# A graph layer with layer norm on one core: 82 split chunks in place of 68, a second copy of the split supports, other dates for the kept loads

## The chip, the cores and the metric

The kernel runs on one core of one Trainium2 chip. A core has a matrix engine (TensorE, PE in the rows), a vector engine (VectorE, DVE), a scalar engine (ScalarE, ACT), GpSimd (POOL) and SyncE (SP), which here issues all transfers. Each works through its own list of instructions in order and waits on semaphores for the others. The metric is the time of the device in microseconds (us).

## The reference

With 8192 nodes, 128 features and a dense float32 matrix `adj` of 256 MB:

```python
degree = jnp.sum(adj, axis=1)
d_is = degree ** (-0.5)
normalized_adj = d_is[:, None] * adj * d_is[None, :]
support = x @ weight
out = normalized_adj @ support
x = _layernorm(x + out, axis=-1)
```

The degree of a row is needed before the row's support can be scaled. So `adj` is needed twice: for the sums of its rows and for the product.

## The kernel before

`adj` is cut into 16 x 16 blocks of 512 x 512 (1 MB in float32, "a chunk"). The kernel runs 16 steps, k = 0 to 15. Step k multiplies the scaled support of row block k with all 16 chunks of column block k, in an order `ROWS[k]`; a chunk's place in it is `pos`, and (k, pos) names one chunk of work below. The product of a chunk goes to one of two rotating PSUM banks (`prod`), and DVE adds it to `out_acc` (the function `fold`); for the six row blocks in `RESIDENT` it stays in a PSUM bank of its own through all steps. In step 15 each finished chunk is transposed on PE (`turn`), and DVE (`residual`), POOL and ACT do the layer norm and SP stores it.

A chunk is multiplied in one of two ways. `multiply` takes it as float32: four calls with 512 columns, which the trace shows as eight matmuls. `multiply_split` takes it in two halves: ACT copies a half to a rounded high part (`split_high`, into one of ten slots `hi`), DVE subtracts it and leaves the low part in place of the chunk (`split_low`), and PE does six matmuls a half: high times high, low support times high, high support times low. `SPLITS` says how many chunks of a step are split, and `SPLIT_AT` at which places. The support of the step is split too, into `s_hi` (ACT) and `s_lo` (DVE).

The slots `hi` lie where other buffers lay earlier: `hi0` to `hi3` on the row sums of rows 0 to 7 (two rows a slot), `hi4` to `hi7` on the buffers for natural pieces, `hi8` and `hi9` on the row sums of rows 8 to 11. `HALVES_FROM` is the first step that may use each, and `wait_half_used` the wait before its first use.

Sums of rows come two ways. For blocks that pass through SBUF in the transposed layout anyway, DVE adds them (`sum_chunk`: one pair sum, one quad sum, one addition to the row's sum). For a far block the kernel loads pieces in the natural layout, which ACT sums (`sum_far_piece`). At pos 13 of step k (`PREPARE_AT`), PE makes the support of row block k+1 and sums the row parts across partitions; then DVE (`finish_degree`), POOL (the power) and ACT (`scale_support`) make the scaled support of step k+1.

Loads are of these kinds: `stream` chunks in a ring of 7 slots, `kept` chunks in 8 slots that serve for the row's sum and two to four steps' products, `extra` chunks of row 0 that are only summed, `piece` (natural, 512 KB or 256 KB), `xt`, `x` and the stores. SP issues them in one order, `LOADS`, sorted by `due()`. Kept chunk (r, j) is due at `KEPT_DUE + KEPT_STEP * (j - r)` places into step r - 1. SP waits before each load until its slot is free, and what is behind it in the list waits too. Before the four `x` loads in step 14 it waits for the chunk (14, 3) (`idle_after`).

What DVE and ACT do in which order is planned when the program is built: `plan()` is a list scheduler with a duration for each task, a rank and the dependences, and its two orders `VECTOR` and `SCALAR` are what the engines run.

Of the kernel before, what the change touches and what calls it, by code (L numbers as in the profile page):

```python
# [6 lines left out]
F32 = mybir.dt.float32  # L7
F32R = mybir.dt.float32r
ALU = mybir.AluOpType
ACT = mybir.ActivationFunctionType  # L10
AX_X = mybir.AxisListType.X

P = 128
N = 8192
F = 128
B = 4
C = B * P
S = N // C
H = 2
# [4 lines left out]
NATURAL = 4  # L24
FAR_W = 2
STREAM_LEAD = 3
KEPT_DUE, KEPT_STEP = 6, 0.5
PIECE_DUE, PIECE_STEP = 12, 0.5
TAIL = 2
PREPARE_AT = S - 1 - TAIL  # L30

EXTRA = 6
RESIDENT = (3, 7, 11, 13, 14, 15)
ROTATING = 2
RESULTS = 4
XG = 4

FIRST_SPLIT = 7
SPLITS = {7: 4, 8: 8, 9: 7, 10: 8, 11: 7, 12: 8, 13: 12, 14: 11, 15: 3}
SPLIT_AT = {k: [2 + 12 * n // count for n in range(count)] for k, count in SPLITS.items()}  # L40
HALVES_FROM = [FIRST_SPLIT] * 4 + [12] * 4 + [11] * 2


def near(r):
# [126 lines left out]


HALF_AT = half_places()
HALF_FREED = [("parts", 7)] * 4 + [("degree", 12)] * 4 + [("parts", 11)] * 2
FOLDS = [(k, pos) for k in range(S) for pos in range(S) if not is_resident(k, pos)]
FOLD_AT = {fold: n for n, fold in enumerate(FOLDS)}
BANK_USES = [("support", 0), ("parts", 0)]
# [10 lines left out]
def plan():  # L188
# [3 lines left out]
    def task(name, engine, time, deps=(), rank=0.0, seen=0.15):  # L192
        tasks[name] = (engine, time, [dep for dep in deps if dep is not None], rank, seen)
        return name
# [63 lines left out]
    for k in range(S):  # L258
        for pos in range(S):
            load = ("stream", k, pos) if pos >= CACHED[k] else ("kept", ROWS[k][pos], k)  # L260
            begin = [load, ("scale", k)]
            if not is_resident(k, pos):
                begin += bank_free("fold", k, pos)
            at = 16.0 * k + pos
            if is_split(k, pos):
                for h in range(H):
                    _, slot, used = HALF_AT[k, pos, h]
                    freed = [("half", *used)] if used else [HALF_FREED[slot]]
                    high, low = ("high", k, pos, h), ("low", k, pos, h)
                    task(high, "ACT", 1.06, [load] + freed + highs[-1:], at - 2 + h * 0.1)  # L270
                    summed = [("pair", *load)] if ("pair", *load) in tasks else []
                    task(low, "DVE", 1.25, [high] + lows[-1:] + summed, at - 1.2 + h * 0.1)
                    highs.append(high)
                    lows.append(low)
                    pe.append(task(("half", k, pos, h), "PE", 1.365, begin + [("low", k, pos, h)]))
                    if h == 0 and pos == SPLIT_AT[k][0]:
                        small = [("half", k - 1, SPLIT_AT[k - 1][-1], H - 1)] if k > FIRST_SPLIT else []
                        task(("small", k), "DVE", 0.65, [("scale", k)] + small, at - 2)
                        tasks["half", k, pos, h][2].append(("small", k))
                done = ("half", k, pos, H - 1)  # L280
            else:
                done = pe.append(task(("chunk", k, pos), "PE", 3.47, begin)) or ("chunk", k, pos)
            task(("free", *load), "none", 0.0, [done] + ([("pair", *load)] if ("pair", *load) in tasks
                                                        else []), 0, 0.0)
            if not is_resident(k, pos):
                staged = [("turn", pos - 2)] if k == LAST and pos >= 2 else []
                task(("fold", k, pos), "DVE", 0.7, [done] + staged, at + 0.8)
            if k == LAST:
                if is_resident(k, pos):
                    task(("copy", pos), "ACT", 0.65, [done] + ([("turn", pos - 2)] if pos >= 2 else []),  # L290
                         at)
                if pos >= 1:
                    turn(pos - 1)
                task(("ln", pos), "DVE", 2.5, [("turn", pos), ("x", pos // B)] +
                     ([("norm", pos - 2)] if pos >= 2 else []), at + 2.5)
                stored = [("store", pos - RESULTS)] if pos >= RESULTS else []
                task(("root", pos), "POOL", 1.0, [("ln", pos)])
                task(("shift", pos), "DVE", 0.2, [("root", pos)], at + 2.6)
                task(("norm", pos), "ACT", 1.7, [("shift", pos)] + stored, at + 3)
            if pos == PREPARE_AT and k < LAST:  # L300
                prepare(k + 1)
# [75 lines left out]
def gnn_layernorm(nc, adj_t, adj_n, x_t, x_n, weight, out):  # L377
    with ExitStack() as ctx:
        def sb(name, shape, kind=F32):
            return ctx.enter_context(nc.sbuf_tensor(name, shape, kind))  # L380
# [15 lines left out]
        quad_sum = sb("quad_sum", [P, C])  # L396
        row_parts = sb("row_parts", [P, C])
        scaled = sb("scaled", [P, 2, B, F])
        s_hi = sb("s_hi", [P, B, F], F32R)
        s_lo = sb("s_lo", [P, B, F], F32R)  # L400
        xt = sb("xt", [P, C])
        w_sb = sb("w_sb", [P, F])
        ident = sb("ident", [P, P])
# [87 lines left out]
        def multiplied(k, pos):  # L491
            return S * k + pos + 1
# [11 lines left out]
        def lo_in(k, pos):  # L504

            if pos < CACHED[k]:
                return cache_lo[:, KEPT_AT[ROWS[k][pos], k][0], :, :]
            return stream_lo[:, RING_AT["stream", k, pos] % RING, :, :]

        def wait_half_used(engine, k, pos, h):  # L510

            _, at, before = HALF_AT[k, pos, h]
            if before is None:
                if at < 4:
                    engine.wait_ge(row_parts_ready, 8)
                elif at < 8:
                    engine.wait_ge(natural_summed, len(PIECES))
                else:
                    engine.wait_ge(row_parts_ready, 12)
            elif before[2] == H - 1:  # L520
                engine.wait_ge(chunk_multiplied, multiplied(before[0], before[1]))
            else:
                engine.wait_ge(half_multiplied, HALF_AT[before][0] // H + 1)
# [91 lines left out]
        def _(act):  # L615
# [11 lines left out]
            def scale_support(r):  # L627
                act.wait_ge(support_ready, r + 1)
                act.wait_ge(d_is_ready, r + 1)
                if r >= 2:  # L630
                    act.wait_ge(chunk_multiplied, multiplied(r - 2, S - 1))
                for b in range(B):
                    nc.scalar.activation(scaled[:, r % 2, b, :], support(r)[:, b, :], ACT.Copy,  # L633
                                         scale=d_is[:, r, b:b + 1]).then_inc(scaled_ready, 1)
                if not SPLITS.get(r):
                    return
                if r > FIRST_SPLIT:

                    act.wait_ge(chunk_multiplied, multiplied(r - 1, SPLIT_AT[r - 1][-1]))
                act.wait_ge(scaled_ready, B * (r + 1))  # L640
                nc.scalar.activation(s_hi[:, :, :], scaled[:, r % 2, :, :], ACT.Copy)\
                    .then_inc(s_hi_ready, 1)

            def split_high(k, pos, h):
# [39 lines left out]
        def _(pe):  # L684
# [51 lines left out]
            def multiply_split(k, pos, target, begin, end):  # L736
                for h in range(H):
                    z, at, _ = HALF_AT[k, pos, h]
                    if h == 0 and pos == SPLIT_AT[k][0]:
                        pe.wait_ge(s_lo_ready, k - FIRST_SPLIT + 1)  # L740
                    pe.wait_ge(lo_ready, z + 1)
                    if h == H - 1 and k == LAST and pos >= 1:
                        turn(pos - 1)
                    for c in range(H):
                        b = h * H + c
                        nc.tensor.matmul(target, s_hi[:, b, :], hi[at][:, c, :],  # L746
                                         start=begin and b == 0, stop=False)
                        nc.tensor.matmul(target, s_lo[:, b, :], hi[at][:, c, :],  # L748
                                         start=False, stop=False)
                        ins = nc.tensor.matmul(target, s_hi[:, b, :], lo_in(k, pos)[:, b, :],  # L750
                                               start=False, stop=end and b == B - 1)
                    ins.then_inc(half_multiplied if h < H - 1 else chunk_multiplied, 1)

# [21 lines left out]
        def _(dve):  # L775
# [64 lines left out]

            def split_low_support(k):
                dve.wait_ge(s_hi_ready, k - FIRST_SPLIT + 1)
                if k > FIRST_SPLIT:

                    dve.wait_ge(chunk_multiplied, multiplied(k - 1, SPLIT_AT[k - 1][-1]))
                nc.vector.tensor_tensor(s_lo[:, :, :], scaled[:, k % 2, :, :],
                                        s_hi[:, :, :].bitcast(F32), ALU.subtract)\
                    .then_inc(s_lo_ready, 1)

            def split_low(k, pos, h):  # L850
# [97 lines left out]
```

## Time and profile before

| | us |
|---|---|
| median of three runs | 997.85 (997.16 to 998.27) |
| the profiled execution | 996.82 |
| its span from the first to the last instruction | 994.9 |
| PE busy | 891.2 (90%) |
| DVE busy | 735.9 (74%) |
| ACT busy | 379.5 (38%) |
| DMA engines' share, mean | 92.6% |

The shares are averages over stages that differ. The transfers run at full rate in the first half (1.02 of the DMA engines' share in the windows of the first steps) and less in the second; PE waits in the first half and hardly in the second.

### The profile page before, as it was taken

How to read it: one execution, taken by the hardware profiler on the slowest of the kernel's cores; microseconds unless marked ns; L12 is line 12 of the kernel's file. 1: busy time of each engine (PE TensorE's matmuls, PEld its weight loads, DVE VectorE, ACT ScalarE, POOL GpSimd, SP SyncE). 2: the span in 40 equal slices, each digit the busy share in tenths (PEclk: the TensorE clock that was granted, in tenths of full speed). 3: DMA queues.
4: the chain of work that ended last, by engine and by line, in shares of the span. 5: the costliest groups of instructions: out<-in, count | busy, mean ns of one | idle time of the engine just before them, and what ended most of it. 6: DMA issues, size and time to landing. Idle time of an engine off the chain costs nothing. (4 is left out here: it accounts for less than half of the span.)

```text
span 994.9 us, 8830 instructions
## 1 busy us (share of the span) xinstructions
PE 891.2 (90%) x2640; PEld 476.6 (48%) x2640; DVE 735.9 (74%) x1073; ACT 379.5 (38%) x648; POOL 43.1 (4%) x40
## 2 busy tenths in 40 slices
PE   0097897898997999999999999999999999999995
PEld 0043343343443444444454565656565666767552
DVE  4565577687775867849598898989896996966586
ACT  3442432423334232240435253443423554633354
POOL 0000000000000000000000000000000000000132
PEclk9999898998999999999999999999999999999998
DMA  9999999999999999999999999899889787859672
GB/s 364 417 413 418 415 413 416 418 413 416 415 417 415 416 416 416 417 416 411 416 375 406 367 407 404 340 409 376 357 321 374 304 327 299 346 217 422 247 273 77
DMA packets 69599, 370.80 MB, mean 373 GB/s; under 512 B 7728, under 2 KB 7856, under 8 KB 35504
## 3 DMA queue, kind: packets, MB, share of 16 engines
q1 hardware_dynamic: 69552, 370.24, 92.6%
q8 instruction: 21, 0.34, 0.1%
q14 instruction: 26, 0.21, 0.1%
HBM read 366.02 MB, written 4.19 MB: 372 GB/s over the span
## 5 line engine op out<-in xcount | busy, mean ns | idle before, releaser
L732 PE MATMUL prod<-stream,scaled 128*128 128x512 f32 x704 | 317.2, 599 | 16.4 <-DMA stream<-adj_t 16.4
L623 ACT ACTIVATE natural<-natural 128x1024 f32<-128x1024 f32 (+1 forms) x184 | 172.2, 936 | 354.3 <-DMA natural<-adj_n 349.3
L732 PE MATMUL resident<-stream,scaled 128*128 128x512 f32 x496 | 229.3, 609 | 24.3 <-DMA stream<-adj_t 24.3
L732 PEld LDWEIGHTS prod<-stream,scaled 128*128 128x128 f32 x704 | 133.4, 192 | 175.9 <-issue 169.4
L809 DVE TENSOR_TENSOR pair_sum<-stream 128x1024 f32<-128x1024 f32 x126 | 154.0, 1222 | 70.5 <-DMA stream<-adj_t 68.0
L648 ACT ACTIVATE hi<-stream 128x1024 fp32r<-128x1024 f32 x110 | 113.1, 1054 | 154.5 <-DMA stream<-adj_t 71.4
L732 PEld LDWEIGHTS resident<-stream,scaled 128*128 128x128 f32 x496 | 93.7, 194 | 141.0 <-issue 104.5
L838 DVE TENSOR_TENSOR out_acc<-prod,out_acc 128x512 f32<-128x512 f32 x140 | 96.0, 687 | 74.3 <-PE prod L732 61.5
L856 DVE TENSOR_TENSOR stream_lo<-stream,hi 128x1024 fp32r<-128x1024 f32 x110 | 131.7, 1218 | 20.5 <-ACT hi L648 20.4
L817 DVE TENSOR_TENSOR quad_sum<-pair_sum 128x512 f32<-128x512 f32 x161 | 111.5, 693 | 17.6 <-DVE row_acc_mid L789 0.9
L732 PE MATMUL prod<-cache,scaled 128*128 128x512 f32 x200 | 89.9, 601 | 3.6 <-ACT scaled L633 3.6
L746 PE MATMUL prod<-hi,s_hi 128*128 128x512 f32 x188 | 83.5, 444 | 3.8 <-DVE out_acc L838 3.5
L748 PE MATMUL prod<-hi,s_lo 128*128 128x512 f32 x188 | 74.4, 395 | 0.0
L809 DVE TENSOR_TENSOR pair_sum<-cache 128x1024 f32<-128x1024 f32 x51 | 62.2, 1220 | 16.2 <-DMA cache<-adj_t 15.7
L732 PEld LDWEIGHTS prod<-cache,scaled 128*128 128x128 f32 x200 | 38.6, 193 | 51.9 <-issue 47.5
L603 POOL TENSOR_TENSOR d_is<-degree,minus_half 128x4 f32<-128x4 f32 x16 | 24.3, 1518 | 891.6 <-DVE degree L870 749.2
L750 PE MATMUL prod<-stream_lo,s_hi 128*128 128x512 f32 x156 | 60.9, 390 | 0.0
L710 PE MATMUL prod<-ones,row_parts 128*128 128x1 f32 x128 | 16.1, 247 | 40.0 <-DVE row_parts L789 40.0
L732 PE MATMUL resident<-cache,scaled 128*128 128x512 f32 x104 | 46.6, 592 | 0.0
L633 ACT ACTIVATE scaled<-prod,d_is 128x128 f32<-128x128 f32 x64 | 18.3, 368 | 69.9 <-issue 61.2
L746 PEld LDWEIGHTS prod<-hi,s_hi 128*128 128x128 f32 x188 | 35.3, 188 | 19.0 <-issue 5.5
L748 PEld LDWEIGHTS prod<-hi,s_lo 128*128 128x128 f32 x188 | 35.3, 188 | 11.6 <-issue 5.0
(53 smaller groups left out, 624.2 us busy)
## 6 DMA issues: line engine op xcount, KB each, us to landing
stream<-adj_t SPq DMA_DIRECT2D x211, 1024.0 KB, 11.2
natural<-adj_n SPq DMA_DIRECT2D x132, 512.0 KB, 9.6
cache<-adj_t SPq DMA_DIRECT2D x51, 1024.0 KB, 10.2
natural<-adj_n SPq DMA_DIRECT2D x52, 256.0 KB, 11.1
xt<-x_t SPq DMA_DIRECT2D x16, 256.0 KB, 10.8
cache<-x_n SPq DMA_DIRECT2D x4, 1024.0 KB, 10.7
out<-cache SPq DMA_DIRECT2D x16, 256.0 KB, 3.3
w_sb<-weight SPq DMA_DIRECT2D x1, 64.0 KB, 2.0
```

Of the source, the lines that this page charges most:

```text
L603: nc.gpsimd.tensor_tensor(d_is[:, r, :], degree[:, :], minus_half[:, :], ALU.pow)\
L623: nc.scalar.activation(piece, piece, ACT.Copy, accum_out=far_parts[:, b, n // B:n // B + 1])\
L633: nc.scalar.activation(scaled[:, r % 2, b, :], support(r)[:, b, :], ACT.Copy, scale=d_is[:, r, b:b + 1]).then_inc(scaled_ready, 1)
L648: nc.scalar.activation(hi[HALF_AT[k, pos, h][1]][:, :, :], chunk[:, h * H:h * H + H, :], ACT.Copy).then_inc(hi_ready, 1)
L732: ins = nc.tensor.matmul(target, scaled[:, k % 2, b, :], chunk[:, b, :], start=begin and b == 0, stop=end and b == B - 1)
L746: nc.tensor.matmul(target, s_hi[:, b, :], hi[at][:, c, :], start=begin and b == 0, stop=False)
L748: nc.tensor.matmul(target, s_lo[:, b, :], hi[at][:, c, :], start=False, stop=False)
L750: ins = nc.tensor.matmul(target, s_hi[:, b, :], lo_in(k, pos)[:, b, :], start=False, stop=end and b == B - 1)
L809: nc.vector.tensor_tensor(pair_sum[:, :, :], chunk[:, 0:2, :], chunk[:, 2:4, :], ALU.add).then_inc(pair_done, 1)
L817: nc.vector.tensor_tensor(row_acc(r) if first else quad_sum[:, :], pair_sum[:, 0, :], pair_sum[:, 1, :], ALU.add).then_inc(quad_done, 1)
L838: ins = nc.vector.tensor_tensor(target, prod[:, bank, :], acc, ALU.add)
L856: nc.vector.tensor_tensor(lo_in(k, pos)[:, h * H:h * H + H, :], chunk[:, h * H:h * H + H, :], hi[at][:, :, :].bitcast(F32), ALU.subtract)\
```

## The change

- Splits start at step 5 and not at step 7, and there are 82 and not 68. Per step from 5 to 15: 2, 4, 5, 6, 8, 7, 10, 9, 12, 14, 5, in place of 0, 0, 4, 8, 7, 8, 7, 8, 12, 11, 3. They are spread over places 2 to 15 of a step, not 2 to 13.
- `s_hi` and `s_lo` get two copies, used in turn by step, and the waits for the step before are gone.
- `hi0` to `hi3` are free from steps 1, 3, 5 and 7 on (all from 7 before), `hi8` from 9 (11 before).
- Kept loads are due 1.25 places apart and not 0.5.
- Row 0 has 7 extra chunks and not 6, and its natural pieces are 12 of 512 KB in place of 12 of 512 KB and 4 of 256 KB.
- `dynamic_dma_scratch_size=1024` is given to the program.

```diff
-KEPT_DUE, KEPT_STEP = 6, 0.5
+KEPT_DUE, KEPT_STEP = 6, 1.25
-EXTRA = 6
+EXTRA = 7
-FIRST_SPLIT = 7
-SPLITS = {7: 4, 8: 8, 9: 7, 10: 8, 11: 7, 12: 8, 13: 12, 14: 11, 15: 3}
-SPLIT_AT = {k: [2 + 12 * n // count for n in range(count)] for k, count in SPLITS.items()}
-HALVES_FROM = [FIRST_SPLIT] * 4 + [12] * 4 + [11] * 2
+FIRST_SPLIT = 5
+SPLITS = {5: 2, 6: 4, 7: 5, 8: 6, 9: 8, 10: 7, 11: 10, 12: 9, 13: 12, 14: 14, 15: 5}
+SPLIT_AT = {k: [2 + 14 * n // count for n in range(count)] for k, count in SPLITS.items()}
+HALVES_FROM = [1, 3, 5, 7, 12, 12, 12, 12, 9, 11]
+NATURAL_HALVES = range(4, 8)
...
-HALF_FREED = [("parts", 7)] * 4 + [("degree", 12)] * 4 + [("parts", 11)] * 2
+HALF_FREED = [("parts", 1), ("parts", 3), ("parts", 5), ("parts", 7)] + [("degree", 12)] * 4 + [("parts", 9), ("parts", 11)]
...
-                        small = [("half", k - 1, SPLIT_AT[k - 1][-1], H - 1)] if k > FIRST_SPLIT else []
-                        task(("small", k), "DVE", 0.65, [("scale", k)] + small, at - 2)
+                        task(("small", k), "DVE", 0.65, [("scale", k)], at - 2)
...
-        s_hi = sb("s_hi", [P, B, F], F32R)
-        s_lo = sb("s_lo", [P, B, F], F32R)
+        s_hi = sb("s_hi", [P, 2, B, F], F32R)
+        s_lo = sb("s_lo", [P, 2, B, F], F32R)
...
-                if at < 4:
-                    engine.wait_ge(row_parts_ready, 8)
-                elif at < 8:
+                if at in NATURAL_HALVES:
                     engine.wait_ge(natural_summed, len(PIECES))
                 else:
-                    engine.wait_ge(row_parts_ready, 12)
+                    engine.wait_ge(row_parts_ready, HALVES_FROM[at] + 1)
...
-                if r > FIRST_SPLIT:
-
-                    act.wait_ge(chunk_multiplied, multiplied(r - 1, SPLIT_AT[r - 1][-1]))
...
-                if k > FIRST_SPLIT:
-
-                    dve.wait_ge(chunk_multiplied, multiplied(k - 1, SPLIT_AT[k - 1][-1]))
```

The planner gives DVE another order in many places. One is the end of step 14 on DVE. Before, from the fold of (14, 10) to the degree of row 15 (`out_acc<-prod` is a fold, `stream_lo` or `cache_lo` a low half, the four rows from `pair_sum` to `row_parts` the sum of chunk (14, 13)):

```order
L838 TENSOR_TENSOR out_acc<-prod,out_acc 128x512
L856 TENSOR_TENSOR stream_lo<-stream,hi5 128x1024
L838 TENSOR_TENSOR out_acc<-prod,out_acc 128x512
L856 TENSOR_TENSOR cache_lo<-cache,hi6 128x1024
L809 TENSOR_TENSOR pair_sum<-stream 128x1024
L789 TENSOR_TENSOR row_acc_new<-row_acc_new,quad_sum 128x512
L817 TENSOR_TENSOR quad_sum<-pair_sum 128x512
L789 TENSOR_TENSOR row_parts<-row_acc_new,quad_sum 128x512
L838 TENSOR_TENSOR out_acc<-prod,out_acc 128x512
```

The same stretch of DVE in the changed kernel, whose lines have other numbers:

```order
L835 TENSOR_TENSOR out_acc<-prod,out_acc 128x512
L850 TENSOR_TENSOR stream_lo<-stream,hi7 128x1024
L835 TENSOR_TENSOR out_acc<-prod,out_acc 128x512
L806 TENSOR_TENSOR pair_sum<-stream 128x1024
L786 TENSOR_TENSOR row_acc_new<-row_acc_new,quad_sum 128x512
L814 TENSOR_TENSOR quad_sum<-pair_sum 128x512
L786 TENSOR_TENSOR row_parts<-row_acc_new,quad_sum 128x512
L850 TENSOR_TENSOR stream_lo<-stream,hi1 128x1024
L835 TENSOR_TENSOR out_acc<-prod,out_acc 128x512
L850 TENSOR_TENSOR stream_lo<-stream,hi2 128x1024
```

The chunk (14, 13) is now split: its low halves (`hi1`, `hi2`) stand behind the four operations of its own sum, where only a fold stood. The low half for step 15 that stood ahead of the sum has moved behind.

SP's list in step 6, from the load of (6, 9) on, before (`cache` is a kept chunk of row 7, `natural` a piece, `stream` a ring chunk):

```order
L546 DMA stream<-adj_t 128x2048 x7
L553 DMA cache<-adj_t 128x2048
L560 DMA natural<-adj_n 128x512
L553 DMA cache<-adj_t 128x2048
L560 DMA natural<-adj_n 128x512
L546 DMA stream<-adj_t 128x2048
L553 DMA cache<-adj_t 128x2048
L560 DMA natural<-adj_n 128x512
L553 DMA cache<-adj_t 128x2048
L560 DMA natural<-adj_n 128x512
L546 DMA stream<-adj_t 128x2048
```

And in the changed kernel:

```order
L546 DMA stream<-adj_t 128x2048 x7
L553 DMA cache<-adj_t 128x2048
L560 DMA natural<-adj_n 128x512 x2
L546 DMA stream<-adj_t 128x2048
L560 DMA natural<-adj_n 128x512
L553 DMA cache<-adj_t 128x2048
L560 DMA natural<-adj_n 128x512
L546 DMA stream<-adj_t 128x2048
L560 DMA natural<-adj_n 128x1024
L535 DMA xt<-x_t 128x512
L553 DMA cache<-adj_t 128x2048
```

The four kept chunks stood ahead of the chunk (6, 11); now two do, and the others stand ahead of (6, 12) and (6, 13). What has been loaded by the end of the step is the same.

## Rows read from the trace of the kernel before

**Rows 1.** PE's waits in the whole span: total, times, longest (us).
```profile
PE prod L710 <- DVE row_parts L789: 40.0, 1, 40.0
PE resident L732 <- DMA stream<-adj_t: 24.3, 14, 5.2
PE prod L732 <- DMA stream<-adj_t: 16.4, 6, 4.7
PE prod L746 <- DVE out_acc L838: 3.5, 3, 2.4
PE resident L746 <- DVE stream_lo L856: 0.4, 1, 0.4
```

**Rows 2.** PE in order of time: start, duration, [idle before <- releaser].
```profile
101.34 4.59 PE L732 MATMUL prod<-stream,scaled 128*128 128x512 f32 x5 [4.65 <-DMA stream<-adj_t]
...
444.73 2.84 PE L732 MATMUL resident<-stream,scaled 128*128 128x512 f32 x6 [1.12 <-DMA stream<-adj_t]
...
496.33 1.05 PE L704 MATMUL prod<-w_sb,xt 128*128 128x128 f32 x8
...
543.62 0.50 PE L746 MATMUL prod<-hi,s_hi 128*128 128x512 f32 x1 [2.43 <-DVE out_acc L838]
...
553.37 1.05 PE L704 MATMUL prod<-w_sb,xt 128*128 128x128 f32 x8
...
910.84 1.45 PE L732 MATMUL resident<-stream,scaled 128*128 128x512 f32 x3
```

**Rows 3.** Windows, one a step (5, 6, 7, 8, 9, 11, 14), then late step 15.
```profile
388.60:448.00 59.40, 57.21 (x145) 25.91 (x144) 39.41 (x52) 17.69 (x36) 1.01 (x1) 1.00 1.02 415
448.00:504.80 56.80, 56.80 (x146) 26.14 (x145) 41.93 (x55) 15.40 (x31) 1.92 (x1) 1.00 1.02 415
504.80:561.80 57.00, 54.57 (x161) 28.85 (x160) 50.18 (x63) 23.96 (x40) 1.93 (x1) 1.00 0.98 395
561.80:615.10 53.30, 52.17 (x177) 31.69 (x176) 47.73 (x58) 24.91 (x37) 1.92 (x1) 1.00 0.96 388
615.10:667.30 52.20, 52.20 (x174) 31.06 (x172) 47.32 (x57) 22.27 (x34) 1.92 (x1) 1.00 0.94 376
719.40:771.70 52.30, 52.30 (x174) 31.27 (x173) 39.45 (x48) 17.20 (x27) 1.92 (x1) 1.00 0.88 345
873.10:922.70 49.60, 49.60 (x189) 34.10 (x188) 32.01 (x36) 16.07 (x19) 1.01 (x1) 1.00 0.80 329
938.00:986.00 48.00, 45.61 (x155) 24.08 (x153) 38.58 (x188) 24.93 (x57) 14.05 (x12) 1.00 0.58 203
```

**Rows 4.** The chain of waits: a float32 chunk, then the starts of two split halves.
```profile
618.97 3.43 PE prod L732 x8
622.40 0.24 PE resident L746
...
623.79 0.24 PE resident L746
```

**Rows 5.** Groups by shape: busy us, mean ns of one, idle before.
```profile
L856 DVE TENSOR_TENSOR stream_lo<-stream,hi 128x1024 fp32r<-128x1024 f32 x110 | 131.7, 1218 | 20.5 <-ACT hi L648 20.4
L641 ACT ACTIVATE s_hi<-scaled 128x512 fp32r<-128x512 f32 x9 | 5.7, 631 | 0.8
```

**Rows 6.** DVE in order of time: a load of step 6, then around (14, 13).
```profile
498.29 1.23 DVE L809 TENSOR_TENSOR pair_sum<-stream 128x1024 f32<-128x1024 f32 x1 [1.97 <-DMA stream<-adj_t]
...
910.13 1.22 DVE L809 TENSOR_TENSOR pair_sum<-stream 128x1024 f32<-128x1024 f32 x1
...
912.78 0.69 DVE L789 TENSOR_TENSOR row_parts<-row_acc_new,quad_sum 128x512 f32<-128x512 f32 x1
```

**Rows 7.** ACT: the high halves of (14, 12), which waited for its load.
```profile
904.43 2.01 ACT L648 ACTIVATE hi<-stream 128x1024 fp32r<-128x1024 f32 x2 [3.63 <-DMA stream<-adj_t]
```

**Rows 8.** PE alone in windows around its second wait in step 0: busy, granted clock, DMA.
```profile
101.00:106.00 5.00, 4.66 (x6) 0.52 1.02 413
106.00:116.00 10.00, 8.06 (x19) 1.00 1.02 414
```

More of the change, by code:

```diff
@@ L636, in scale_support @@
                     return
-                if r > FIRST_SPLIT:
-                    act.wait_ge(chunk_multiplied, multiplied(r - 1, SPLIT_AT[r - 1][-1]))
                 act.wait_ge(scaled_ready, B * (r + 1))
-                nc.scalar.activation(s_hi[:, :, :], scaled[:, r % 2, :, :], ACT.Copy)\
+                nc.scalar.activation(s_hi[:, r % 2, :, :], scaled[:, r % 2, :, :], ACT.Copy)\
                     .then_inc(s_hi_ready, 1)
@@ L745, in multiply_split @@
                         b = h * H + c
-                        nc.tensor.matmul(target, s_hi[:, b, :], hi[at][:, c, :],
+                        nc.tensor.matmul(target, s_hi[:, k % 2, b, :], hi[at][:, c, :],
                                          start=begin and b == 0, stop=False)
-                        nc.tensor.matmul(target, s_lo[:, b, :], hi[at][:, c, :],
+                        nc.tensor.matmul(target, s_lo[:, k % 2, b, :], hi[at][:, c, :],
                                          start=False, stop=False)
-                        ins = nc.tensor.matmul(target, s_hi[:, b, :], lo_in(k, pos)[:, b, :],
+                        ins = nc.tensor.matmul(target, s_hi[:, k % 2, b, :], lo_in(k, pos)[:, b, :],
                                                start=False, stop=end and b == B - 1)
@@ L842, in split_low_support @@
                 dve.wait_ge(s_hi_ready, k - FIRST_SPLIT + 1)
-                if k > FIRST_SPLIT:
-                    dve.wait_ge(chunk_multiplied, multiplied(k - 1, SPLIT_AT[k - 1][-1]))
-                nc.vector.tensor_tensor(s_lo[:, :, :], scaled[:, k % 2, :, :],
-                                        s_hi[:, :, :].bitcast(F32), ALU.subtract)\
+                nc.vector.tensor_tensor(s_lo[:, k % 2, :, :], scaled[:, k % 2, :, :],
+                                        s_hi[:, k % 2, :, :].bitcast(F32), ALU.subtract)\
                     .then_inc(s_lo_ready, 1)
@@ L940 @@
     }
-    nc = bacc.Bacc("TRN2", target_bir_lowering=False, num_devices=1)
+    nc = bacc.Bacc("TRN2", target_bir_lowering=False, num_devices=1, dynamic_dma_scratch_size=1024)
     aps = {name: nc.dram_tensor(name, a.shape, F32, kind="ExternalInput").ap()
```

## The prediction

> **What bounds the kernel now.** I read the list of waits first, since busy shares here are means over stages. PE stands idle in its waits on DMA 20 times, 40.7 us together, and once 40.0 us at the start; all its waits on DVE after that are a few us [rows 1]. In PE's timeline the last wait on a load ends at 444.73, in step 5, at its chunk (5, 15); after it the longest is the 2.43 us before 543.62, put down to a fold [rows 2]. The windows by step say the same: in step 5 PE has 57.21 busy of 59.40 and the DMA engines are full (1.02, 415 GB/s); from step 8 on PE is busy all but 1 us of each step while the DMA share falls from 0.96 to 0.80 [rows 3]. So there are two regimes: up to 444.73 the transfers set the pace, from there on PE's work does, with DVE at 80 to 90% beside it. PE time saved before 444.73 is returned as a longer wait on DMA; saved after it, it counts unless something new is late.
>
> **The price of a split.** In the chain a float32 chunk takes 3.43 us (618.97 to 622.40) and a split half 1.39 us (622.40 to 623.79), so a split chunk 2.78 and each split saves PE 0.65 us [rows 4]. It costs DVE two low halves of 1.22 us = 2.44 [rows 5] and ACT about 2.0 us for its pair of high halves [rows 7].
>
> **Part by part.**
>
> Splits of step 5 (2, at pos 2 and 9): both lie ahead of the wait that ends at 444.73. The megabytes ahead of the load of (5, 15) are the same in both orders (172.75 by counting the list), and the DMA engines are full, so PE still starts (5, 15) at 444.7. Worth 0.
>
> Splits from step 6 on: 80 in place of 68, so 12 x 0.65 = 7.8 us less PE work. Does DMA allow it? The load of (6, 15) landed at 498.29, where DVE's sum stopped waiting for it [rows 6], and PE began that chunk at 496.33 + 1.7 for support and parts + 3.43 for (6, 14) = 501.5 [rows 2]: 3.2 us to spare, against 4 x 0.65 = 2.6 saved by then. To (7, 15) the list has 21.25 MB more, 22.3e6 bytes at the 416 GB/s of full engines = 53.6 us, so it can land at 551.9; PE began it at 553.37 + 1.7 + 3.43 = 558.5. 6.6 to spare, against 9 - 4 = 5 splits = 3.3, and 5.7 with the 2.43 us wait regained. Later steps move less per step at shares of 0.96 and below [rows 3]. The bound by transfers comes close in steps 6 and 7 and doesn't bind.
>
> The tail of step 14: three more splits there (pos 13, 14, 15), worth -1.95, and included above. But (14, 13) is loaded late. SP holds the x loads until (14, 3) is done, and 8.25 MB stand from there to this load. (14, 12) landed at 904.43, where ACT's wait ended [rows 7]; two loads of 1 MB follow to (14, 13), 5.0 us, so it lands near 909.4. PE began it at 910.84 [rows 2]. As float32 it needs nothing but the load. As a split it needs the low half, and DVE's order has the chunk's whole sum ahead of that: from the pair sum at 910.13 to the end of the row parts at 913.47 are 3.34 us [rows 6]. The low half for step 15 that stood ahead moves away, so the sum starts at 909.45 and ends at 912.8, the low half at 914.0. PE, ready at 910.84, waits 3.15 us; the fold and the second low half add 0.35. Both load and PE hang on (14, 3), and all places 4 to 12 were split before and are now, so a gain made earlier shifts both alike and leaves this wait. Cost +3.5. What follows has room: between the row parts and step 15 PE has 7.3 us of other work, and of the chain to the scaled support POOL's power took 1.01 us in this step [rows 3].
>
> Other DVE and ACT waits: the ones from 444.73 to step 14 sum to 3.9 [rows 1]. The kept loads spread from 3 sums in a row to one every one or two chunks, which should shorten the 2.43 us (the fold of (7, 9) stood behind three kept sums). Against it, DVE gets 12 x 2.44 = 29 us more work in the same steps: step 9 goes from 47.3 busy in 52.2 to 49.8 in 51.6, step 11 from 39.5 in 52.3 to 46.8 in 50.4, step 6 from 41.9 to 51.7 in 54.2 [rows 3]. The bounds are -3.9 (all gone) and +4 (as much again); since the fullest steps before (7 and 8, near 90%) had all of these waits and more steps will now be as full, but they cost just 1 to 2 us a step, I take -0.5.
>
> Second copy of `s_hi` and `s_lo`: the removed waits stood in front of the `s_hi` copy, and ACT's idle before those nine is 0.8 us in all [rows 5]. Alone it gives 0; it lets splits sit at pos 14 and 15. Start: row 0 has one more sum on DVE (2.6 us) and 4 fewer small pieces on ACT; the 40.0 us wait ends with the last load either way, and the same megabytes come. Bounds -0.5 to +0.5, taken 0. Later kept loads in steps 0 to 5: same bytes by each step's end, 0. Two more splits in step 15 are in the 7.8; DVE was 38.6 busy in 48 there [rows 3], so one or two more pairs of low halves fit.
>
> **Sum.** -7.8 + 3.5 - 0.5 = -4.8 us. The profiled execution took 996.82, so 992.0; the median shown is 1.0 above it, so 993.0.
>
> **A rule on the clock.** After the wait of 4.65 us that ended at 101.34 the granted clock in the window 101 to 106 was 0.52, the level of 1.2 GHz, and full again (2.4 GHz) from 106 on; after the 2.43 us at 543.62 it stayed 1.00 [rows 2, 3, 8]. The Trainium skill (TensorE: Matmul & The Clock Gate, "What's actually happening") says that the array's clock falls to 1.2 GHz when it has been idle and comes back only under sustained work; the trace agrees for the long wait and not for the short one. By that rule the new wait of 3.15 us could cost more than its length.
>
> **Rivals.**
>
> A, the bubble in step 14 is small or the other waits vanish. For it: 3.9 us of waits that the spread may remove [rows 1], and the sum in step 14 could start as soon as the load lands. Against: the order on DVE is fixed. Gain 7.8 + 1, time 989.
>
> B, the clock. The 3.15 us wait lies between one that dropped the clock and one that did not. If it drops, some 4.2 us of matmuls run at half rate (101.34 to 105.5) and 2.1 us are lost: 995.1.
>
> C, the transfers or the late loads bind. If DMA can't follow in steps 6 and 7 or splits late in a step wait for their loads in several steps (a split needs its chunk some 4 us before PE does, where it is summed first), the gain up to step 9, 4 splits = 2.6, and another 1.5 are lost: 997. That is no change.
>
> D, DVE becomes the bound: slower. Its place is steps 6, 9 and 11, where DVE comes to 93 to 97% of the step. Every fold that comes late holds a PSUM bank and so PE. Each extra split has 2.44 us on DVE and gives 0.65 back on PE; from a share of 0.27 of that work that PE has to wait for, there is no gain, and from 0.35 with the bubble it is slower than before. At 0.5, 14.6 - 7.8 + 3.5 = +10: 1008; at 0.35 about 1001.5. For it: the fold that already held PE 2.43 us in a step with DVE at 88%. Against it: DVE had 62.6 us idle in the six windows shown of steps 6 to 14, and step 8 at 90% lost only 1.1 us of PE [rows 3].
>
> **Chances.** The forecast 0.45 (990.5 to 994.5 its own range), A 0.2, B 0.12, C 0.13, D 0.1. Less than 0.2% (2.0 us) can't be told from no change here: below 995.85 faster, above 999.85 slower. Faster: the forecast, A and most of B, 0.73; the same: C, the rest of B and mild D, 0.18; slower: the rest of D, 0.09. The range: down to 988.5 (A with all waits gone would be 986, left out), up to 998.5, which takes in B and C and leaves most of D out.
>
> **What would show it.** In the profile after: the last wait of PE on a stream load still at about 444.7, a little longer waits before it in step 5; support matmuls of steps 7 and 8 (496.33 and 553.37 before) 2 to 3 and 3 to 5.5 us earlier; the wait at (14, 13), about 3 us, put down to `stream_lo`, and the granted clock behind it; DVE at 95% in step 9 with waits of PE on folds of less than 2 us a step. Wrong would be: waits on stream loads after 450 (C), waits on folds or low halves of over 8 us in sum without the one of step 14 (D), or no wait at (14, 13) (A).

## The result, and the profile after

| | us | ratio to the kernel before, 95% interval |
|---|---|---|
| kernel before | 998.06 (997.16 to 998.51) | |
| changed kernel | 992.34 (990.94 to 993.47) | 0.9943 (0.9926 to 0.9960) |
| changed kernel, measured again with its variants | 992.27 (991.59 to 993.29) | 0.9946 (0.9932 to 0.9960) |

The change makes the kernel 5.7 us faster; 993.0 had been forecast. The profiled execution was the slowest of its four (993.47, span 991.5); the second profile of the same kernel had 991.61 with a span of 989.6. Against the profile before (span 994.9) that is -3.4 and -5.3 us, so a reading of one profile is good to about 2 us here.

PE's waits in the changed kernel, whole span: total, times, longest (us). They answer to [rows 1]; the float32 chunks are now line 729, the split ones 743 to 747, the transposes 719.

```profile
PE prod L707 <- DVE row_parts L786: 39.6, 1, 39.6
PE prod L729 <- DMA stream<-adj_t: 23.5, 7, 4.6
PE resident L729 <- DMA stream<-adj_t: 14.0, 10, 2.5
PE resident L743 <- DVE stream_lo L850: 4.3, 3, 2.5
PE prod L743 <- DVE out_acc L835: 2.7, 2, 1.5
```

The waits on DMA come to 37.5 us (40.7 before) and those of split chunks on low halves and folds to 7.0 (3.9 before). PE in order of time, with the rows that answer to [rows 2]:

```profile
444.14 3.27 PE L729 MATMUL resident<-stream,scaled 128*128 128x512 f32 x7 [1.11 <-DMA stream<-adj_t]
...
493.17 1.05 PE L701 MATMUL prod<-w_sb,xt 128*128 128x128 f32 x8
...
545.03 0.50 PE L743 MATMUL resident<-hi,s_hi 128*128 128x512 f32 x1 [0.85 <-DVE stream_lo L850]
...
571.67 0.50 PE L743 MATMUL prod<-hi,s_hi 128*128 128x512 f32 x1 [1.50 <-DVE out_acc L835]
...
729.12 0.50 PE L743 MATMUL prod<-hi,s_hi 128*128 128x512 f32 x1 [1.21 <-DVE out_acc L835]
...
797.26 0.50 PE L743 MATMUL resident<-hi,s_hi 128*128 128x512 f32 x1 [0.98 <-DVE stream_lo L850]
...
908.31 0.50 PE L743 MATMUL resident<-hi,s_hi 128*128 128x512 f32 x1 [2.49 <-DVE stream_lo L850]
...
911.55 0.72 PE L701 MATMUL prod<-w_sb,xt 128*128 128x128 f32 x5
...
924.95 0.66 PE L719 MATMUL resident<-ident,row_acc_new 128*128 128x128 f32 x4 [0.74 <-ACT row_acc_new L652]
```

The last wait on a load ends at 444.14, at (5, 15) again, 0.6 us earlier than before. The support of step 7 begins at 493.17 and not at 496.33: 2.6 us more gained in step 6, its four splits. The 2.43 us at (7, 11) are gone. New are 0.85, 1.50, 1.21 and 0.98 us in steps 7, 8, 11 and 12, and the 2.49 us at 908.31, which is (14, 13). The support of row 15 follows that chunk at 911.55, so the chunk itself took 3.24 us and not 2.78. Windows by step, to be held against [rows 3] (steps 5, 6, 8, 9, 11, 14):

```profile
388.60:447.50 58.90, 55.71 (x152) 27.12 (x151) 43.70 (x57) 22.19 (x41) 1.01 (x1) 1.00 1.01 411
447.50:501.50 54.00, 54.00 (x160) 28.75 (x159) 46.30 (x58) 21.44 (x37) 1.01 (x1) 1.00 1.00 406
556.50:611.00 54.50, 53.00 (x169) 30.39 (x168) 47.23 (x58) 22.42 (x35) 1.01 (x1) 1.00 0.94 382
611.00:663.00 52.00, 52.00 (x178) 32.13 (x177) 47.86 (x58) 25.07 (x38) 1.01 (x1) 1.00 0.96 390
715.00:767.00 52.00, 50.80 (x186) 33.33 (x185) 46.91 (x55) 23.05 (x33) 1.92 (x1) 1.00 0.89 354
868.00:919.50 51.50, 48.95 (x203) 36.55 (x202) 41.72 (x46) 23.98 (x27) 1.92 (x1) 1.00 0.81 335
```

Step 14's window is longer than before (51.50 for 49.60; it reaches some 0.6 us into step 15), though the step has three more splits. DVE there, around (14, 13), in order of time:

```profile
903.07 0.69 DVE L835 TENSOR_TENSOR out_acc<-prod,out_acc 128x512 f32<-128x512 f32 x1 [0.21 <-PE prod L747]
903.77 1.23 DVE L806 TENSOR_TENSOR pair_sum<-stream 128x1024 f32<-128x1024 f32 x1
904.92 0.69 DVE L786 TENSOR_TENSOR row_acc_new<-row_acc_new,quad_sum 128x512 f32<-128x512 f32 x1
905.71 0.69 DVE L814 TENSOR_TENSOR quad_sum<-pair_sum 128x512 f32<-128x512 f32 x1
906.43 0.69 DVE L786 TENSOR_TENSOR row_parts<-row_acc_new,quad_sum 128x512 f32<-128x512 f32 x1
907.04 1.22 DVE L850 TENSOR_TENSOR stream_lo<-stream,hi 128x1024 fp32r<-128x1024 f32 x1
```

The four operations of the chunk's sum take 3.35 us, then the low half comes, and at its end (908.26) PE starts.

### The profile page after: what moved, and what is told of

It reads as the page before. It is cut to its first block, busy times and chain, and to the rows that moved or that the text cites. A ratio compares the mean times of both kernels' runs of the same rounds, so it can differ in the third digit from the quotient of the medians.

```text
span 991.5 us, 9022 instructions
## 1 busy us (share of the span) xinstructions
PE 885.9 (89%) x2696; PEld 488.3 (49%) x2696; DVE 769.9 (78%) x1106; ACT 403.4 (41%) x670; POOL 38.5 (4%) x40
## 4 chain that ended last, share of the span: by engine, by line
DMA 47%; PE 44%; ACT 4%; DVE 3%; issue 2%; SPq 1%; POOL 0%; DVEq 0%; ACTq 0%
DMA natural<-adj_n 39%; PE prod L729 13%; PE resident L729 11%; DMA stream<-adj_t 7%; PE prod L743 4%; PE prod L745 4%; PE prod L747 4%; ACT natural L623 3%; PE resident L743 2%; PE resident L745 2%; PE resident L747 2%; PE prod L701 1%; DMA cache<-adj_t 1%; PE resident L719 1%; PE prod L707 1%
## 5 line engine op out<-in xcount | busy, mean ns | idle before, releaser
L729 PE MATMUL prod<-stream,scaled 128*128 128x512 f32 x632 | 291.6, 610 | 24.4 <-DMA stream<-adj_t 23.5
L645 ACT ACTIVATE hi<-stream 128x1024 fp32r<-128x1024 f32 x138 | 141.8, 1053 | 207.1 <-DMA stream<-adj_t 111.1
L729 PE MATMUL resident<-stream,scaled 128*128 128x512 f32 x456 | 208.2, 600 | 14.0 <-DMA stream<-adj_t 14.0
L729 PEld LDWEIGHTS prod<-stream,scaled 128*128 128x128 f32 x632 | 122.4, 196 | 171.7 <-issue 167.0
L850 DVE TENSOR_TENSOR stream_lo<-stream,hi 128x1024 fp32r<-128x1024 f32 x138 | 164.6, 1218 | 8.2 <-ACT hi L645 8.2
L729 PEld LDWEIGHTS resident<-stream,scaled 128*128 128x128 f32 x456 | 85.2, 191 | 116.2 <-issue 90.0
L743 PE MATMUL prod<-hi,s_hi 128*128 128x512 f32 x224 | 101.1, 451 | 2.7 <-DVE out_acc L835 2.7
L745 PE MATMUL prod<-hi,s_lo 128*128 128x512 f32 x224 | 88.6, 396 | 0.0
L747 PE MATMUL prod<-stream_lo,s_hi 128*128 128x512 f32 x192 | 75.1, 391 | 0.0
L743 PE MATMUL resident<-hi,s_hi 128*128 128x512 f32 x104 | 47.2, 454 | 4.5 <-DVE stream_lo L850 4.3
```

What stands on the lines that cost most here:

```text
L645: nc.scalar.activation(hi[HALF_AT[k, pos, h][1]][:, :, :], chunk[:, h * H:h * H + H, :], ACT.Copy).then_inc(hi_ready, 1)
L729: ins = nc.tensor.matmul(target, scaled[:, k % 2, b, :], chunk[:, b, :], start=begin and b == 0, stop=end and b == B - 1)
L743: nc.tensor.matmul(target, s_hi[:, k % 2, b, :], hi[at][:, c, :], start=begin and b == 0, stop=False)
L745: nc.tensor.matmul(target, s_lo[:, k % 2, b, :], hi[at][:, c, :], start=False, stop=False)
L747: ins = nc.tensor.matmul(target, s_hi[:, k % 2, b, :], lo_in(k, pos)[:, b, :], start=False, stop=end and b == B - 1)
L850: nc.vector.tensor_tensor(lo_in(k, pos)[:, h * H:h * H + H, :], chunk[:, h * H:h * H + H, :], hi[at][:, :, :].bitcast(F32), ALU.subtract)\
```

## The experiments

Each ran with its profile and beside the kernel before. "Changed" is 0.9946, measured with the first three variants on the same chip. The later ones ran on three other chips, so they are compared with the changed kernel by their ratios to the kernel before. How far PE is ahead of the kernel before at a given chunk was read from the starts of the chunks in the two traces.

**The changed kernel again.**

> The changed kernel as it is, beside the variants of it that share its chip. Both theories: about 0.994 of the kernel before (992 us), the wait of PE at (14, 13) again about 2.5 us, the last wait on a stream load at (5, 15) near 444 us.

0.9946. The waits of 0.95, 1.48, 0.98 and 2.4 us in steps 7, 8, 12 and 14 are there again; the 1.21 us in step 11 is not. So it belongs to that one execution.

**(14, 13) in float32.**

```diff
+SPLIT_AT[14].remove(13)
```

> The changed kernel, with (14, 13) multiplied as float32 again (13 splits in step 14, 81 in all). My theory: the wait of 2.5 us at (14, 13) is there because the chunk's sum stands between its load and its low half; as float32 the chunk needs only the load, which landed 4.6 us before PE began it (2.0 before it would have without the wait). The wait goes, the split's 0.65 us is lost: -1.8 us against the changed kernel. Rival: DVE is behind at that point anyway, and the wait moves to the split of (14, 14) or to step 15: 0 to +0.65 us.

988.92, ratio 0.9916 (0.9901 to 0.9932): 3.35 us less than the changed kernel, where I had expected 1.8. PE's waits from 900 on:

```profile
PE resident L720 <- DVE row_acc_new L836: 1.6, 2, 0.8
```

The wait on the low half is gone, and the rival (the wait moves) has fallen. By the traces, 2.0 us of the gain is there by (14, 15), as expected (-6.7 us against -4.7 for the repeat). The rest comes in step 15: the repeat waits 0.7 us for ACT's copy, which stands behind the scaling and the late high halves in ACT's list, and this kernel doesn't. A late chunk near the end cost its length and 1.3 us more behind it.

**The x loads two places later.**

```diff
-        out.insert(out.index(("stream", LAST - 1, S - TAIL - XG + g)), ("x", g))
+        out.insert(out.index(("stream", LAST - 1, S - XG + g)), ("x", g))
```

> The changed kernel, with the four x loads two places later in the list of loads (before (14, 12) to (14, 15) in place of (14, 10) to (14, 13)). (14, 13) then has two x loads ahead of it and not four, and lands some 5 us earlier against PE. My theory: the wait at (14, 13) goes and the split stays: -2.5 us against the changed kernel. Rival: what holds PE there is DVE's order and load, not the date of the load: the wait stays at 1.5 us or more, or an x load is now late for the first norm of step 15: 0 or slower.

990.96, ratio 0.9932 (0.9915 to 0.9949), 1.3 us less than the changed kernel; the intervals overlap. In the trace the wait at (14, 13) is gone with the split kept, as theory had it:

```profile
900.03 1.22 DVE L806 TENSOR_TENSOR pair_sum<-stream 128x1024 f32<-128x1024 f32 x1
...
903.29 1.22 DVE L850 TENSOR_TENSOR stream_lo<-stream,hi 128x1024 fp32r<-128x1024 f32 x1
```

The sum starts 3.7 us earlier than in the changed kernel. So the date of the load was the cause. The profiled span is 987.3, 2.3 under the repeat's, close to the 2.5 expected; the median shows half of it. The six executions of e2 fall into two groups: three with spans of 987.3 to 988.2 us, and three with 989.7 to 989.8, which is no better than the repeat (989.6 to 991.2). What the second group loses was not profiled.

**No splits in steps 5 and 6.**

```diff
-FIRST_SPLIT = 5
-SPLITS = {5: 2, 6: 4, 7: 5, 8: 6, 9: 8, 10: 7, 11: 10, 12: 9, 13: 12, 14: 14, 15: 5}
+FIRST_SPLIT = 7
+SPLITS = {7: 5, 8: 6, 9: 8, 10: 7, 11: 10, 12: 9, 13: 12, 14: 14, 15: 5}
```

> The changed kernel without the 2 splits of step 5 and the 4 of step 6 (76 in all, first in step 7). My theory: those of step 5 are worth nothing, as PE waits for the load of (5, 15) in any case, those of step 6 are worth 0.65 us each: +2.6 us against the changed kernel, all of it after 445 us. Rival 1: every split counts: +3.9 us. Rival 2: transfers bind in step 6 too (PE began (6, 15) just as it landed): 0 to +1 us.

999.02, ratio 1.0010 (1.0001 to 1.0020): 6.75 us more than the changed kernel, not 2.6. PE of this kernel, in order of time:

```profile
444.45 3.70 PE L729 MATMUL resident<-stream,scaled 128*128 128x512 f32 x8 [1.14 <-DMA stream<-adj_t]
...
496.23 1.05 PE L701 MATMUL prod<-w_sb,xt 128*128 128x128 f32 x8
...
518.87 6.11 PE L729 MATMUL prod<-stream,scaled 128*128 128x512 f32 x8 [4.17 <-DVE out_acc L835]
524.42 0.80 PE L743 MATMUL prod<-hi,s_hi 128*128 128x512 f32 x1
...
915.08 0.50 PE L743 MATMUL resident<-hi,s_hi 128*128 128x512 f32 x1 [2.39 <-DVE stream_lo L850]
...
919.54 0.69 PE L701 MATMUL prod<-w_sb,xt 128*128 128x128 f32 x4
```

(5, 15) begins at 444.45 without splits in step 5 and at 444.25 with them in the repeat: worth nothing, as forecast. The support of step 7 is 3.0 us later than in the repeat (493.27), 2.8 of it lost in step 6, whose four splits had been put at 2.6. So up to there the theory holds, and both rivals fall. The rest comes after. PE waited 4.17 us before (7, 3) for a fold, since DVE did three sums in a row ahead of the two folds (515.60 is the third pair sum); in the repeat a fold follows each such sum:

```profile
515.60 1.23 DVE L806 TENSOR_TENSOR pair_sum<-stream 128x1024 f32<-128x1024 f32 x1
...
518.14 1.28 DVE L835 TENSOR_TENSOR out_acc<-prod,out_acc 128x512 f32<-128x512 f32 x2
```

Then (7, 3) itself took 5.55 us (518.87 to 524.42) where a float32 chunk takes 3.43: PE's clock was at half. It fell once more behind the 2.39 us wait at (14, 13), and that chunk took 4.46 us (915.08 to 919.54) for the 3.24 of the changed kernel. The windows (the granted clock is the third number from the end):

```profile
519.00:524.00 5.00, 5.00 (x7) 2.09 (x8) 4.89 (x6) 1.33 (x4) 0.00 (x0) 0.52 0.02 5
...
915.00:920.00 5.00, 4.92 (x16) 3.66 (x17) 5.00 (x6) 3.90 (x5) 0.00 (x0) 0.66 1.01 421
```

So some 3.3 us of this kernel's loss in the profile is clock. That the planner's order doesn't fit the real times, and that this is why the sums stand together, is argued and not shown; it led to e9 and e11 below.

**The second copy alone.**

```diff
-        s_hi = sb("s_hi", [P, B, F], F32R)
+        s_hi = sb("s_hi", [P, 2, B, F], F32R)
...
-                    act.wait_ge(chunk_multiplied, multiplied(r - 1, SPLIT_AT[r - 1][-1]))
-                    dve.wait_ge(chunk_multiplied, multiplied(k - 1, SPLIT_AT[k - 1][-1]))
```

> The kernel before with the second copy of the split supports alone (and the smaller scratch that makes room for it), same 68 splits at the same places. My theory: the removed waits cost nothing before, since no split stood later than pos 13: 0 us against the kernel before (within 1 us). Rival: they held ACT or DVE at the start of steps: -1.5 us or more.

The second copy of `s_lo`, the smaller scratch and the planner's dependence go with it. 997.63, ratio 0.9992 (0.9981 to 1.0003): no change that can be told.

**The dates of the kept loads alone.**

```diff
-KEPT_DUE, KEPT_STEP = 6, 0.5
+KEPT_DUE, KEPT_STEP = 6, 1.25
```

> The kernel before with the kept loads due 1.25 places apart and not 0.5, nothing else. My theory: same bytes by each step's end, so nothing in steps 0 to 5; DVE's three kept sums in a row in step 7 are spread, so the wait of 2.43 us at (7, 11) shrinks: -1 to -2.4 us. Rival: the waits on folds only move: 0, or slower by some later loads.

999.15, ratio 1.0010 (1.0001 to 1.0018), 0.9 us more: the rival was right. The support of step 8 does begin 1.8 us earlier (551.56 for 553.37 in [rows 2]), so the 2.43 us wait shrank (to 0.57), but PE then waits elsewhere, 5.5 us on folds and low halves after 450 for 4.1 before:

```profile
574.17 3.70 PE L732 MATMUL prod<-stream,scaled 128*128 128x512 f32 x8 [1.34 <-DVE out_acc L838]
```

**The extra chunk alone.**

```diff
-EXTRA = 6
+EXTRA = 7
```

> The kernel before with 7 extra chunks of row 0 and not 6, nothing else. PE was 0.4 to 0.6 us earlier from step 0 on in the changed kernel, which I put down to this. Theory: -0.5 us, seen in the trace as (5, 15) beginning at about 444.1 and not 444.7; too small for the times. Rival: 0 in the trace as well, and the 0.6 us came from the order of the kept loads.

996.33, ratio 0.9984 (0.9973 to 0.9995), by the ratio 1.6 us less. (5, 15) begins at 444.07, 0.7 us earlier, and PE keeps that lead: theory right on the start, and its origin is this edit. Another 1.0 us is gained at (8, 12), where the planned order differs.

**Six splits in step 5.**

```diff
-SPLITS = {5: 2, 6: 4, 7: 5, 8: 6, 9: 8, 10: 7, 11: 10, 12: 9, 13: 12, 14: 14, 15: 5}
+SPLITS = {5: 6, 6: 4, 7: 5, 8: 6, 9: 8, 10: 7, 11: 10, 12: 9, 13: 12, 14: 14, 15: 5}
```

> The changed kernel with 6 splits in step 5 in place of 2 (86 in all). My theory: PE is 2.6 us earlier by pos 10 of step 5 and then waits 2.6 us longer for its loads, (5, 15) begins at 444.1 as before: 0 us against the changed kernel. Rival: splits count wherever they stand: -2.6 us. A second way to be wrong: DVE, 43.7 busy of 58.9 in step 5 and now 53.5, delays the row's sums: up to +2 us.

994.89, ratio 0.9968 (0.9957 to 0.9980), 2.2 us over the changed kernel by the ratios. They didn't gain, and step 5 lost, by waits on low halves, 1.78 us at 419.73 and 4.42 at 437.15 (its window 388.6 to 448 has DVE 51.88 busy of 59.40):

```profile
437.15 0.79 PE L743 MATMUL resident<-hi,s_hi 128*128 128x512 f32 x1 [4.42 <-DVE stream_lo L850]
...
442.43 1.44 PE L701 MATMUL prod<-w_sb,xt 128*128 128x128 f32 x8
```

The second, shown here, is (5, 13), whose load lands just as PE wants it (in the changed kernel PE waits for it). It is the fault of (14, 13) over again: a split of a chunk that is summed needs its load over 4 us before PE does. And the wait cost more than its length: the clock fell behind it, and (5, 13) took 5.28 us (437.15 to 442.43) in place of 2.78.

```profile
437.00:443.00 6.00, 5.85 (x15) 4.69 (x16) 5.89 (x8) 4.81 (x7) 0.00 (x0) 0.50 1.02 426
```

After this PE was 3.3 us behind the kernel before at (5, 15), though all loads had come. At (14, 13) this kernel too lost the clock behind its wait: 2.46 us, then a granted clock of 0.50 from 911 to 914.

**Six splits more.**

```diff
-SPLITS = {5: 2, 6: 4, 7: 5, 8: 6, 9: 8, 10: 7, 11: 10, 12: 9, 13: 12, 14: 14, 15: 5}
+SPLITS = {5: 2, 6: 4, 7: 5, 8: 8, 9: 10, 10: 7, 11: 12, 12: 9, 13: 12, 14: 14, 15: 5}
```

> The changed kernel with 6 splits more: 8 in step 8, 10 in step 9, 12 in step 11 (88 in all). Tests where DVE becomes the bound. DVE was 47.2 busy of 54.5 in step 8, 47.9 of 52.0 in step 9, 46.9 of 52.0 in step 11; each pair of low halves adds 2.3, so step 9 would need 52.5 of 50.7. My theory: PE saves 3.9 us of its own work and waits at least as much longer for folds and low halves: 0 to +4 us against the changed kernel. Rival: there is room left, since work can move between steps: -2 us or more.

1010.28, ratio 1.0123 (1.0107 to 1.0139): 18 us over the changed kernel, much more than expected. PE's waits from 450 to 930 in this kernel, with the one at (14, 13):

```profile
PE resident L743 <- DVE stream_lo L850: 14.8, 6, 4.4
PE prod L743 <- DVE stream_lo L850: 3.0, 6, 1.1
PE prod L729 <- DVE out_acc L835: 1.5, 1, 1.5
```

The waits of the repeat of the changed kernel, from 450 to 920:

```profile
PE resident L743 <- DVE stream_lo L850: 4.3, 3, 2.4
PE prod L743 <- DVE out_acc L835: 1.5, 1, 1.5
```

That is 13.5 us more, and 12.9 with step 15. DVE isn't simply full: in 561 to 615 it is busy 48.99 us of 54.00. The four longest waits, 4.41, 2.24, 3.32 and 3.75 us, are for low halves that stand in DVE's list behind the sum of a chunk whose load was still on its way, and DVE stood idle for those loads 1.95, 1.66, 2.90 and 1.27 us. The first and the third:

```profile
607.21 1.23 DVE L806 TENSOR_TENSOR pair_sum<-stream 128x1024 f32<-128x1024 f32 x1 [1.95 <-DMA stream<-adj_t]
...
772.05 1.23 DVE L806 TENSOR_TENSOR pair_sum<-stream 128x1024 f32<-128x1024 f32 x1 [2.90 <-DMA stream<-adj_t]
```

Behind the first, third and fourth of these waits the clock fell:

```profile
611.00:615.00 4.00, 3.98 (x9) 2.65 (x10) 3.90 (x5) 1.06 (x1) 0.00 (x0) 0.57 1.02 424
...
776.00:782.00 6.00, 5.78 (x10) 3.49 (x11) 5.22 (x6) 4.85 (x9) 1.03 (x1) 0.50 0.28 83
```

The window 925 to 929 reads as the first of these two (0.57). The clock not granted in the three (0.43 of 4 us, 0.50 of 6, 0.43 of 4) comes to some 6 us, an estimate of the cost. Whether other dates in the plan would undo this with 88 splits was not tried. So of the 18.5 us between the two profiled spans, 12.9 are waits and 6 clock, less 3.9 for the six splits; some 3 us are not accounted for.

**The splits and the second copy alone.**

```diff
-KEPT_DUE, KEPT_STEP = 6, 1.25
-EXTRA = 7
+KEPT_DUE, KEPT_STEP = 6, 0.5
+EXTRA = 6
```

> The changed kernel with the kept loads due 0.5 apart and 6 extra chunks, as before: the 82 splits, their slots and the second copy alone. My theory: the 12 splits that count carry the gain. The extra chunk alone was worth 1.6 us, the kept loads' dates alone cost 0.9: +0.5 to +1.5 us against the changed kernel. Rival: the splits need the later kept loads, since with three kept sums in a row DVE is late for the low halves late in the step: +3 us or more.

996.53, ratio 0.9979 (0.9968 to 0.9991): -2.1 us against the kernel before, +3.3 against the changed one. By the ratios the parts alone give -2.1 (this), -1.6 (extra chunk), +0.9 (dates of the kept loads), together -2.8; all at once they give -5.4. So the dates of the kept loads seem to cost alone and to pay beside the splits; each of the four numbers is good to 0.8 to 1.4 us, and the difference of 2.6 is not far above that. The size is the rival's, its place is not: the waits that the changed kernel doesn't have are a longer one for the fold at (8, 4), 1.85 us for 1.48, and one for ACT's scaling at the start of step 9.

```profile
572.47 0.50 PE L743 MATMUL prod<-hi,s_hi 128*128 128x512 f32 x1 [1.85 <-DVE out_acc L835]
...
615.57 7.10 PE L729 MATMUL prod<-cache,scaled 128*128 128x512 f32 x16 [0.96 <-ACT scaled L633]
```

Behind the 1.85 us the clock fell, which costs another 1.7 us (0.37 of 4.5); behind the repeat's 1.48 at the same chunk it stayed at 1.00.

```profile
572.50:577.00 4.50, 4.50 (x13) 3.58 (x14) 1.67 (x3) 1.06 (x1) 0.00 (x0) 0.63 0.79 331
```

**The planner with measured durations, on e1.**

```diff
-            events.append((now + size * 2.47, name, "moved"))
+            events.append((now + size * 2.52, name, "moved"))
...
-                    pe.append(task(("half", k, pos, h), "PE", 1.365, begin + [("low", k, pos, h)]))
+                    pe.append(task(("half", k, pos, h), "PE", 1.39, begin + [("low", k, pos, h)]))
...
-                done = pe.append(task(("chunk", k, pos), "PE", 3.47, begin)) or ("chunk", k, pos)
+                done = pe.append(task(("chunk", k, pos), "PE", 3.43, begin)) or ("chunk", k, pos)
```

> e1 (the changed kernel with (14, 13) in float32) with the planner's durations set to what the traces show: 2.52 us a megabyte in place of 2.47, 3.43 us a float32 chunk in place of 3.47, 1.39 us a split half in place of 1.365. Only orders on DVE and ACT change, for instance the fold of (8, 0) moves ahead of the sum of (8, 6). My theory: the waits left after 450 us (1.5 us at (8, 4), 1.0 at (12, 9), 0.9 at (7, 13), about 1 in step 11 in one run) are orders planned for other times than the real ones; most go: -2 to -3 us against e1. Rival: DVE is simply full there, and the waits move elsewhere: within 1 us of e1.

986.57, ratio 0.9884 (0.9866 to 0.9902): the fastest of all, 3.2 us under e1 and 6.2 under the changed kernel by the ratios. PE's waits from 450 to 925:

```profile
PE prod L730 <- DVE out_acc L836: 1.3, 1, 1.3
PE resident L744 <- DVE stream_lo L851: 0.9, 1, 0.9
```

3.5 us of waits in e1 became 2.2; the one at (8, 4) is gone. Those 1.3 us are what the traces show (spans 985.1 and 986.3); the 3.2 of the ratios come from two chips, and the medians themselves differ by 2.4.

**The same durations on the kernel before.** The edit is the same three lines.

```diff
-            events.append((now + size * 2.47, name, "moved"))
+            events.append((now + size * 2.52, name, "moved"))
```

> The kernel before, with nothing changed but the planner's three durations, as in e9 (2.52 us a megabyte, 3.43 a float32 chunk, 1.39 a split half). Theory 1: wrong durations cost as much before as after, since PE's waits on DVE after 445 us were 3.9 us in the profile: -2 to -3 us against the kernel before. Theory 2: the plan matters more the fuller DVE is (it was busy 395 us of 478 before and 416 of 475 after): within 1.5 us of the kernel before.

999.34, ratio 1.0013 (1.0003 to 1.0023): 1.3 us more. PE's waits from 450 to 985 there:

```profile
PE resident L746 <- DVE stream_lo L856: 2.6, 2, 2.4
PE prod L746 <- DVE stream_lo L856: 2.3, 2, 1.7
```

The waits on folds went and waits on low halves came. So true durations are not better by themselves. That they helped in e9 is measured; that they would help any schedule is refuted.

## Why the prediction was right

- **Two regimes, split at (5, 15).** Right. The last wait on a load ends at 444.14. Without the two splits of step 5 (e6) PE began (5, 15) within 0.2 us of the same time, and six splits (e5) brought nothing but new waits. "DVE at 80 to 90% beside it" was read too high for the end: by [rows 3] it was 75% in step 11 and 65% in step 14.
- **0.65 us a split from step 6 on.** Right where nothing else is in the way: step 6 gave 2.6 us for four, and e6 lost 2.8 there. Of the 7.8 us of the sum this is the carrying term.
- **Transfers in steps 6 and 7.** Right that they don't bind, and just so: the DMA share is 1.00 in step 6.
- **The wait at (14, 13).** Right in place, mechanism and releaser; the wait was 2.49 (2.4 in the repeat) for 3.15, since the sum, which begins as the load lands, began 2.05 us before PE was ready (903.77 for 905.82) and not 1.39. With the 0.46 that the chunk itself took longer, the 0.35 of the second half in it, the cost was 2.95 for 3.5. That it would leave step 15 alone ("what follows has room") was wrong: e1 gained 1.3 us beyond it.
- **Other waits, -0.5.** Wrong in the first profile, right in the second: up to step 14 they come to 4.5 us in the one (0.85, 1.50, 1.21, 0.98) and to 3.4 in the other, for 3.9 before. The 2.43 us went as forecast, and others came. DVE was less full than worked out, 86, 92 and 90% in steps 6, 9 and 11 for 95, 97 and 93.
- **Step 15.** Put at its two splits alone. Its waits grew from 1.5 us before to 2.9 (2.3 in the repeat).
- **Second copy, 0.** Right (e3). **Kept loads in steps 0 to 5, 0.** Right. **Start, 0 within 0.5.** It was -0.6, and e7 shows it is the extra chunk.
- **The sum.** -4.8 forecast; -3.4 and -5.3 in the two profiled executions, -5.7 in the medians. With the measured terms the sum closes: -7.8 - 0.6 + 2.95 + 0.6 + 1.4 = -3.45 for the first profile. So the mechanism carries, and part of the closeness is luck: a term left out (-0.6 at the start) and one too large (3.5 for 2.95) met the waits in step 15 that I had not seen, and the wait at (14, 13) did not cost the clock.
- **Rivals.** B did not happen in the two profiles of the changed kernel: the granted clock stays 1.00 in the window of the 2.49 us wait, 906 to 912, at the level of 2.4 GHz. But its mechanism is real, and nothing in the prediction says why it stayed away. The same wait at the same chunk was 2.46 us in e5, 2.39 in e6 and 3.75 in e8, and in these three the clock fell behind it, which made the chunk 1.2 us longer (4.4 to 4.5 for 3.24); in e10 it was 2.39 us and the clock stayed. So a forecast without B had luck. C fell: no wait on a stream load after 444.14. A fell, as the wait was there. D was not true of this change. What e8 brought in its stead is order and dates of loads, and the clock, at DVE shares below the 93 to 97% that D had named. D's arithmetic has a slip too: with the bubble its own terms break even at a share of (7.8 - 3.5) / 29.3 = 0.15 and not 0.35, and a share of 0.35 gives +6.0 us, near 1003.8, and not 1001.5.

The window for the clock in the changed kernel:

```profile
906.00:912.00 6.00, 3.62 (x17) 2.73 (x18) 5.97 (x7) 4.02 (x5) 0.00 (x0) 1.00 1.01 419
```

What stays open: some 3 us of e8's 18; whether the later kept loads truly pay only beside the splits; what half of e2's executions lose; and what decides whether the clock falls behind a wait of some 2 us. Each kernel has one profile (the changed one two), so how often it falls in the executions behind the medians is not known either.

## What to carry to other kernels

Find the last point at which the transfers hold the bound engine; work saved before it is worth nothing, and work saved after it counts in full until a helper engine is late. When a step gets a further input (here a low half), check for each chunk how long before its use the load lands, and what stands ahead of the helper operation in its engine's list: a chunk with less to spare than that list takes is better left as it was (3.4 us in e1). A wait of some 2 us of the bound engine in the middle of full work can cost its own length and 1 to 2 us of half clock behind it, so look at the granted clock behind each one. And where an order is planned by a program, an edit is also a new order: single edits moved the time by a microsecond or more through the order alone, and with a helper engine near 90% busy the order decides: a sum that waits for its load also holds the low half behind it (e8).

## What the runs showed of the hardware

PE's clock at a wait from step 5 to step 14, in the profiles: it fell to half during or behind waits of 4.42 and 2.46 us (e5), 4.17 and 2.39 (e6), 4.41, 3.32 and 3.75 (e8) and 1.85 (e10). It stayed full at 2.43 us (before), 2.49 and 1.50 (changed), 2.38 and 1.48 (repeat), 2.39 (e10), 2.39 and 1.74 (e11), 1.78 and 1.76 (e5) and 2.24 (e8). So between 1.85 and 2.49 us the length of the wait alone does not tell which it will be. At half clock a float32 chunk took 5.55 us (e6), part of it at the full clock again, and a split one 5.28 (e5).

The power on POOL (128 x 4) took 1.01 us in steps 0 to 5 and 14 of the kernel before and 1.92 from step 6 to 13, in the changed kernel 1.01 up to step 10 and 1.92 after, for the same operands. It hid behind other work in each case; what sets it was not tried.
